# q's inverse norm multiplied into the scores in PSUM, scores on 64-row tiles, another order of calls, and full-height first maxima

### Which function is being tuned?

```python
def attn_layer(x, Wqkv, qs, ksc, Wo):            # 16 heads of 64, window 32, 1024 tokens
    q, k, v = jnp.split(x @ Wqkv, 3, -1)          # then split into heads
    q = l2norm(q) * qs                            # t / max(norm(t), 1e-12)
    k = l2norm(k) * ksc
    q = q * cos * scale + rotate_half(q) * sin * scale
    k = k * cos * inv + rotate_half(k) * sin * inv
    out = local_attention(q, k, v)                # each window of 32 sees itself and the one before
    return out @ Wo

def local_attention(q, k, v):
    sim = jnp.einsum('bhwie,bhwje->bhwij', bq, bk2) * QK_SCALE
    sim = jnp.where(mask, -jnp.finfo(sim.dtype).max, sim)
    attn = jax.nn.softmax(sim, -1)
    return jnp.einsum('bhwij,bhwje->bhwie', attn, bv2)
```

### What was edited?

q is no longer normalised ahead of its rotation: the raw q is rotated, and `scale_scores` multiplies its inverse norm into the masked scores in PSUM, ahead of the row maximum. The keys lose the zero blocks: a head's 64 rows make one product of 64 rows by 32 columns with 64 moving columns, and even and odd heads go to the two banks from the two halves of the array; `score` fills both in one call. One key copy per bank is left of two. The mask is placed by two 64-row products. The calls of all four compute engines are reordered. In the full attention the first round of maxima uses 128-row products from the ninth on.

```diff
     LATER = 2
+    NARROW = 8
...
-                if n >= 3:
+                if n >= 2:
...
                 sp.dma_start(bo[:, :], w["bo"]).then_inc(w_loaded, 16)
             sp.wait_ge(qx_zeroed, 1)
+            place_queries(0)
             place_queries(1)
             place_shift(0)
...
-                    pe.wait_ge(qx_placed[n % 2], 16 * GRP * (n // 2 + n % 2))
+                wide = n > 0 or i >= NARROW
+                if i == (0 if n else NARROW):
+                    pe.wait_ge(qx_placed[n % 2], 16 * GRP * (n // 2 + 1))
                 pe.wait_ge(slot_read, max(at - SLOT_BANKS + 1, 0))
-                q_rows = QX[:, n % 2, j] if n else QS[rows_of(j), qb, g]
-                k_rows = KS[:, kg] if n else KS[rows_of(j), kg]
+                q_rows = QX[:, n % 2, j] if wide else QS[rows_of(j), qb, g]
+                k_rows = KS[:, kg] if wide else KS[rows_of(j), kg]
                 mm = pe.matmul(bank[:, 0:width], q_rows[:, qt * P:(qt + 1) * P], k_rows[:, kh * CH:kh * CH + width],
                                start=True, stop=not diagonal)
...
-        W.k_t = sb("k_t", [P, HP, 2, WIN + 2 * P])
+        W.k_t = sb("k_t", [P, HP, WIN + 2 * P])
...
-        mask = sb("mask", [P, QT, 2 * WIN], BF16)
+        mask = sb("mask", [P, 2, 2 * WIN], BF16)
+        place = sb("place", [P, P], BF16)
...
-        rn = sb("rn", [P, 2, LH])
+        rn_q = sb("rn_q", [P, 2, LH])
+        rn_k = sb("rn_k", [P, LH])
...
-                def score(f):
+                def score():
...
-                        pe.wait_ge(consts_made, 2)
-                    pe.wait_ge(ex_ready, max(2 * (m - 1) + f + 1, 0))
-                    pe.matmul(pS[f][:, :], ident_b[:, :], bcast_mid(mask[:, m % NT, :], HP), start=True, stop=False, skip_group_check=True)
-                    for h in range(HP // 2):
+                        pe.wait_ge(consts_made, 3)
+                    pe.wait_ge(ex_ready, 2 * m)
+                    for f in range(2):
+                        rows = slice(f * LD, (f + 1) * LD)
+                        pe.matmul(pS[f][:, :], place[rows, :], bcast_mid(mask[rows, min(m % NT, 1), :], HP),
+                                  start=True, stop=False, skip_group_check=True)
+                    k0 = b * P
+                    for h in range(HP):
                         for w in range(NW):
-                            k0 = b * P + w * WIN
-                            mm = pe.matmul(pS[f][w * WIN:(w + 1) * WIN, h * P:(h + 1) * P],
-                                           q_t[:, 4 * f + h, w * WIN:(w + 1) * WIN], k_t[:, 4 * f + h, :, k0:k0 + 2 * WIN],
-                                           start=False, stop=True, skip_group_check=True)
+                            for f in range(2):
+                                rows = slice(f * LD, (f + 1) * LD)
+                                mm = pe.matmul(pS[f][w * WIN:(w + 1) * WIN, h * 2 * WIN:(h + 1) * 2 * WIN],
+                                               q_t[rows, h, w * WIN:(w + 1) * WIN],
+                                               k_t[rows, h, k0 + w * WIN:k0 + (w + 2) * WIN],
+                                               start=False, stop=True, skip_group_check=True)
                     mm.then_inc(sc_ready, 1)
...
                 project(0)
+                project(1)
                 shift(1, 2)
-                project(1)
+                out_project()
                 norm(2)
-                out_project()
                 weight_rows()
                 project(2)
                 project(3)
+                qk_rows(0)
                 mlp(0)
-                qk_rows(0)
-                norm(0)
+                project(4)
+                project(5)
                 mix(0)
-                project(4)
                 qk_rows(1)
                 mlp(1)
-                norm(1)
                 mix(1)
-                project(5)
-                score(0)
+                score()
+                norm(0)
                 mlp(2)
-                score(1)
                 mixed_rows()
                 mlp(3)
                 shift(0, 1)
+                norm(1)
             steps(body)

...
-                        act.wait_ge(qn_ready, max(2 * (n - 1) + side + 1, 0))
+                        if side:
+                            act.wait_ge(qn_ready, n)
+                        else:
+                            act.wait_ge(rot_s_ready, max(2 * (n - 1) + 1, 0))
+                            act.wait_ge(rot_c_ready, max(2 * (n - 1) + 1, 0))
...
-                        act.activation(k_t[:, :, :, 0:WIN].rearrange("p h c n -> p (h c) n"),
-                                       k_t[:, :, :, 2 * P:2 * P + WIN].rearrange("p h c n -> p (h c) n"), ACT.Copy).then_inc(prev_copied, 1)
+                        act.activation(k_t[:, :, 0:WIN], k_t[:, :, 2 * P:2 * P + WIN], ACT.Copy).then_inc(prev_copied, 1)
                     for f in range(2):
                         act.wait_ge(qk_t, 4 * m + 2 + f + 1)
-                        for c in range(2):
-                            mm = act.activation(k_t[c * LD:(c + 1) * LD, 4 * f:4 * f + 4, c, WIN + b * P:WIN + (b + 1) * P],
-                                                pT[f][c * LD:(c + 1) * LD, :].rearrange("p (h n) -> p h n", n=P), ACT.Copy)
-                        mm.then_inc(qk_evac, 1)
+                        act.activation(k_t[:, 4 * f:4 * f + 4, WIN + b * P:WIN + (b + 1) * P],
+                                       pT[f][:, :].rearrange("p (h n) -> p h n", n=P), ACT.Copy).then_inc(qk_evac, 1)
...
+                    act.wait_ge(ex_tr, 2 * m)
+                    act.activation(ex[:, f::2, :], pS[f][:, :].rearrange("p (h n) -> p h n", n=2 * WIN),
...
+                exponentials(1, 2)
                 read_chunk(0)
                 read_chunk(1)
-                exponentials(1, 2)
                 offset()
                 copy_weights()
                 read_chunk(2)
                 read_chunk(3)
                 gates(0)
                 copy_queries()
+                copy_keys()
+                high_weights()
+                gates(1)
+                gates(2)
+                read_chunk(4)
                 squares()
-                read_chunk(4)
-                copy_keys()
-                gates(1)
                 read_chunk(5)
-                gates(2)
                 copy_mixed()
                 exponentials(0, 1)
-                high_weights()
             steps(body)

...
+                        if side:
+                            pool.wait_ge(qn_ready, n)
+                        else:
+                            pool.wait_ge(scaled, max(2 * (n - 1), 0))
+                        rn = rn_k[:, :] if side else rn_q[:, n % 2]
+                        pool.tensor_tensor(rn, ssg[:, side], mhalf[:, :].to_broadcast([P, LH]), ALU.pow).then_inc(rn_ready, 1)
...
-                        pool.wait_ge(qn_ready, 2 * n + side + 1)
+                        if side:
+                            pool.wait_ge(qn_ready, n + 1)
+                        else:
+                            pool.wait_ge(proj_read, 6 * n + 2)
+                            if n == 0:
+                                pool.wait_ge(w_lo_ready, PIECES)
                         pool.wait_ge(rot_k_ready if side else rot_q_ready, n)
-                        pool.tensor_tensor(rot_c[:, side], qn[:, side], bcast_mid(tab_g[:, 0, side, :], LH),
+                        pool.tensor_tensor(rot_c[:, side], qn[:, 1] if side else raw[:, 0], bcast_mid(tab_g[:, 0, side, :], LH),
                                            ALU.mult).then_inc(rot_c_ready, 1)
...
                 inverse_norms(1)
+                rotate_cosine(0)
+                low_weights()
                 norm_power()
-                rotate_cosine(0)
                 rotate_queries()
-                low_weights()
                 rotate_cosine(1)
             steps(body)
...

-                def normalise(side):
+                def normalise_keys():

                     if on(0):
-                        dve.wait_ge(rn_ready, 2 * n + side + 1)
-                        dve.wait_ge(rot_c_ready, max(2 * (n - 1) + side + 1, 0))
-                        dve.tensor_tensor(qn[:, side], raw[:, side], bcast_last(rn[:, side], LD), ALU.mult).then_inc(qn_ready, 1)
+                        dve.wait_ge(rn_ready, 2 * n + 2)
+                        dve.wait_ge(rot_c_ready, 2 * n)
+                        dve.tensor_tensor(qn[:, 1], raw[:, 1], bcast_last(rn_k[:, :], LD), ALU.mult).then_inc(qn_ready, 1)
+
+                def scale_scores(f):
+
+
+                    if on(1):
+                        m = n - 1
+                        sc = pS[f][:, :].rearrange("p (h n) -> p h n", n=2 * WIN)
+                        dve.wait_ge(sc_ready, m + 1)
+                        dve.wait_ge(rn_ready, 2 * m + 1)
+                        dve.tensor_tensor(sc, sc, bcast_last(rn_q[:, m % 2, f::2], 2 * WIN), ALU.mult).then_inc(scaled, 1)

                 def rotate_sine(side):

```

(91 more changed lines are left out.)

2 lines of the change are left out of this document (removed).

### What did one profiled run look like?

The page is one execution under the profiler, slowest core; times in us unless marked ns, Lnnn a source line. Parts: engine busy times, 40 slices in busy tenths (PEclk is TensorE's granted clock), DMA queues, the critical chain, the costliest instruction groups (busy, mean ns, idle before and its releaser), DMA issues. The chain is left out here.

```text
span 1418.1 us, 32161 instructions; the slowest of 8 cores (1398.5 to 1418.1 us)
## 1 busy us (share of the span) xinstructions
PE 1299.7 (92%) x12187; PEld 868.8 (61%) x12187; DVE 1137.6 (80%) x1838; ACT 922.9 (65%) x1595; POOL 881.8 (62%) x456
## 2 busy tenths in 40 slices
PE   7999999758999999999999999999999997799954
PEld 5433333236777777777777777777777776444432
DVE  4977787079999999999999999999999994266336
ACT  3455566446777777777887787777777774224522
POOL 3223420079998899889988998899988880100011
PEclk7578899869999999999999999999999999569966
DMA  2000000062444445344544464444534332000000
GB/s 64 16 9 9 17 9 2 8 165 76 105 128 102 105 97 123 87 102 97 128 91 105 105 135 95 106 106 98 132 81 90 85 86 53 24 16 10 2 1 8
DMA packets 229224, 102.07 MB, mean 72 GB/s; under 512 B 210720, under 2 KB 214176, under 8 KB 228944
## 3 DMA queue, kind: packets, MB, share of 16 engines
q1 hardware_dynamic: 228880, 99.43, 30.3%
q0 software_dynamic: 192, 0.59, 0.1%
HBM read 71.41 MB, written 25.56 MB: 68 GB/s over the span
## 5 line engine op out<-in xcount | busy, mean ns | idle before, releaser
L1605 POOL TENSOR_TENSOR lt_rn<-lt_ssg,lt_mhalf 128x16 f32<-128x16 f32 x96 | 278.1, 2903 | 34.8 <-DVE lt_ssg L1705 32.2
L694 DVE TENSOR_REDUCE att_row_max<-att_pM 128x1 f32<-128x512 f32 (+1 forms) x352 | 215.2, 661 | 64.0 <-PE att_pM L483 40.6
L1613 POOL TENSOR_TENSOR lw_rot_c<-lw_qn,lt_tab_g 128x1024 f32<-128x1024 f32 x96 | 266.1, 2772 | 0.0
L621 ACT ACTIVATE att_PT<-att_pS 128x1024 f32<-128x1024 f32 (+3 forms) x192 | 166.5, 916 | 101.1 <-PE att_pS L568 63.2
L1723 DVE TENSOR_TENSOR lt_rot_s<-lw_qn,lt_tab_g 128x512 f32<-128x512 f32 x192 | 194.2, 1052 | 3.6
L643 POOL CAST att_shift_parts<-att_shift 16x128 fp32r<-16x128 f32 x12 | 3.4, 280 | 262.0 <-DVE att_shift L704 262.0
L1712 DVE TENSOR_TENSOR lw_qn<-lt_raw,lt_rn 128x1024 f32<-128x1024 f32 x96 | 156.9, 1635 | 0.3 <-POOL lt_rn L1605 0.3
L1271 PE MATMUL lt_pP<-lw_w_hi,lt_x_hi 128*128 128x512 f32 x288 | 146.6, 509 | 10.2 <-DVE lw_w_lo L1670 6.3
L1629 POOL TENSOR_TENSOR lt_rot_s<-lt_rot_s,lw_rot_c 128x1024 f32<-128x1024 f32 x48 | 140.6, 2929 | 7.4 <-DVE lt_rot_s L1723 0.6
L1697 DVE TENSOR_REDUCE lt_ss<-lt_sq 128x8 f32<-128x512 f32 x192 | 128.2, 668 | 10.0 <-ACT lt_sq L1462 8.6
L483 PE MATMUL att_pM<-att_KS,att_QX 128*128 128x512 f32 (+1 forms) x296 | 125.9, 496 | 3.6 <-DVE att_row_max L694 2.8
(11 more groups left out here) (288 smaller groups left out, 2710.0 us busy)
## 6 DMA issues: line engine op xcount, KB each, us to landing
lw_v_blk<-lt_v SPq DMA_DIRECT2D x384, 128.0 KB, 4.1
lt_v<-lt_v_sb SPq DMA_DIRECT2D x48, 512.0 KB, 4.7
lw_stage<-l_wqkv SPq DMA_DIRECT2D x30, 256.0 KB, 2.8
lw_w_o<-l_wo SPq DMA_DIRECT2D x6, 512.0 KB, 4.7
att_QX<-att_QS SPq DMA_DIRECT2D x40, 64.0 KB, 2.0
lw_w<-l_w SPq DMA_DIRECT2D x6, 341.0 KB, 4.8
lw_w<-l_w SPq DMA_DIRECT2D x6, 192.0 KB, 5.4
lw_qn<-l_wqkv SPq DMA_DIRECT2D x4, 256.0 KB, 3.9
```

What stands on the lines that cost most here:

```text
L621: act.activation(PT[:, (2 * i + h) % 4, :, c0:CH], pS[h][:, :, c0:CH], ACT.Exp).then_inc(exps, 1)
L694: dve.tensor_reduce(row_max[:, j * QSLOT + qt, kh:kh + 1], bank[:, 0:width], AX.X, ALU.max).then_inc(slot_read, 1)
L1605: pool.tensor_tensor(rn[:, side], ssg[:, side], mhalf[:, :].to_broadcast([P, LH]), ALU.pow).then_inc(rn_ready, 1)
L1613: pool.tensor_tensor(rot_c[:, side], qn[:, side], bcast_mid(tab_g[:, 0, side, :], LH), ALU.mult).then_inc(rot_c_ready, 1)
```

### How fast was the old version?

| | before |
|---|---|
| time, median of 3 runs (lowest, highest) | 1408.81 us (1408.46, 1410.3) |
| the profiled execution's own time | 1420.11 us |
| its span on the slowest core (core 4) | 1418.1 us |
| spans of the 8 cores | 1398.5 to 1418.1 us |
| busy over the span: PE, VectorE, ScalarE, GpSimd | 92%, 80%, 65%, 62% |

### Faster or slower?

The edit cost 4.2% of the run time.

The kernel became slower: a median of 1468.05 us (1463.25 to 1473.4) against 1408.63 us for the kernel before in the same runs, a ratio of 1.0421 (95% interval 1.0391 to 1.0451). The forecast was 1384 us with a range to 1416. Ratios in this document leave out disturbed executions, medians do not.

What follows compares the result with a forecast made beforehand. The prediction took PE (98% busy) and VectorE (94%) as joint bounds of the local transformer; both were to give about 0.5 us a tile, 48 x 0.5 = 24 us, for 1384 us, range 1355 to 1416.

Steps and rivals of the forecast that it cites:

- the exchange on VectorE: Local transformer, VectorE: q's normalisation (1.62 us a tile) traded for two score multiplications of 0.68 us, net saving 0.25 us, plus 0.2.
- The bound: Local transformer: PE (98% busy) and VectorE (94%) are nearly full, so both must get shorter for the period to shrink.
- PE's score batch: Both score calls on PE: 2.66 us becomes about 2.0 us if the array halves overlap, saving 0.6 us.
- The rival named in the forecast: PE's scores: halves do not overlap, 25 ns a record, 1.0 us a tile more, 1460 us; chance of slower 0.19.
- VectorE's sum: VectorE per tile: minus 1.62 us normalisation, plus two passes at 0.68 us, net 0.25 us saved, and 0.2 us added.
- minus 0.2 for less contention: VectorE: 0.2 us for the dropped normalisation being stretched beside GpSimd's and q's rotation no longer waiting for GpSimd's power.
- the forecast's 18.5: Local transformer's tile period: six projections make a tile, so 600 us hold 195/6 = 32.5 tiles of 18.5 us.
- The period: Local transformer's pipeline: the period shrinks as both full engines get shorter, each giving about 0.5 us a tile.
- The maxima: Full-height first maxima: they stay behind VectorE's reductions and are given 1 us.

### Why was the prediction wrong?

The forecast was 24 us faster, from a saving on both full engines at once. The kernel became 59 us slower. The main cause of the measured outcome is the two multiplications of the scores on VectorE: taking them alone out of the changed kernel, which leaves q's norm out, brings the ratio from 1.0421 to 1.0188 and gives back 30 us of the 56 us that the local transformer had become longer. Two steps of the forecast failed: the exchange on VectorE was priced as a saving of 0.45 us a tile and cost 0.37 us, and the period was taken to follow the work of the two full engines, with nothing put down for new waits.

The parts can be followed one by one, as times of the local transformer: 920 us before; 914 with q's normalisation left out; 945 with the two multiplications put in; 983 with the 64-row score tiles (and the first maxima, worth nothing alone) on top; 975 with the new order of calls, which is the change. So the multiplications cost some 30 us wherever q's normalisation is gone, and the tiles with the new order account for the rest of the loss. The tiles' 38 us depend on what stands beside them: put on the kernel before alone they cost 8.

**The bound.** The forecast took both PE (98%) and VectorE (94%) as limits, each of which had to shrink. As a condition this was right, and each of two runs shows one side of it. The 64-row tiles alone took PE to 93% and the time to 1.0057 of before. q's normalisation alone, left out, took VectorE to 85% and the time to 0.9941. Neither saving bought much while the other engine stayed full. But it was not enough: with the two multiplications taken out of the changed kernel VectorE had 16.23 us of work a tile and PE 17.10, both less than before (17.15 and 17.83), and a tile took 18.71 us where it had taken 18.20.

**PE's score batch.** Forecast: about 2.0 us after 2.66, if the two halves of the array overlap. Measured: 1.81 us, 128 records in 1.56 us. This step held, and saved more than forecast; with the tiles alone PE's work fell from 17.83 to 17.12 us a tile. The Trainium skill, "TensorEngine Tiling (Array Packing)", Key Properties, says that different tiles can run weight loads and products in parallel; this trace agrees, with 12 ns a record (1.56 us / 128), against 34 ns for the old records of twice the rows and twice the columns (1.08 us for 32), though no run separates the overlap from the smaller size of a record. The rival named in the forecast, halves that do not overlap and 25 ns a record, did not happen; its 1460 us lies near the result for another reason.

**VectorE's sum.** Forecast: minus 1.62 us for q's normalisation and minus 0.2 for less contention, plus two passes of 0.68, together 0.45 us less. This step failed, and first in the term that is dropped. The 1.62 us was the mean over q's and k's normalisations, and the forecast took the dropped one for one of the long ones. In the trace of before q's lasted 1.22 us in each of the 48 tiles; the long ones were k's, of 1.21 to 3.4 us. Two passes last 1.38 us, so by their own rows the exchange adds 0.16 us.

VectorE's time a tile can be worked out as its busy share over 500 to 1100 us times the period of a tile, taken from the first maximum of the first tile to that of the last, over 47 (18.20 us before; the forecast's 18.5 came from a count of projections, and its sum does not use it). The windows of the kernels before (core 4) and after (core 2), us busy of PE, its weight loads, VectorE, ScalarE and GpSimd, then granted clock, DMA share and GB/s:

```profile
500.00:1100.00 600.00, 587.76 (x6900) 459.42 (x6899) 565.55 (x866) 477.19 (x884) 536.51 (x235) 1.00 0.46 106
500.00:1100.00 600.00, 545.30 (x8213) 443.10 (x8213) 520.72 (x822) 392.72 (x751) 468.69 (x218) 0.92 0.42 98
```

It fell from 17.15 to 15.40 us with q's normalisation left out. That is 1.75 us, near the forecast's 1.82, but by luck: 1.22 were q's own, and the rest came as the rotations and normalisation that were left lasted less long. It rose from 17.15 to 19.19 us with the two passes added, 2.04 us where 1.36 was forecast, and from 15.40 to 17.52 us when they were added to the kernel without q's normalisation. Against the kernel before, this last kernel, with the old order and the old score tiles, has 0.37 us more where 0.45 less was forecast.

Why the passes cost more than they last is seen in how VectorE and GpSimd meet. A timeline of the kernel before, with two normalisations beside GpSimd:

```profile
704.11 2.91 POOL L1605 TENSOR_TENSOR lt_rn<-lt_ssg,lt_mhalf 128x16 f32<-128x16 f32 x1 [0.37 <-DVE lt_ssg L1705]
705.13 1.22 DVE L1712 TENSOR_TENSOR lw_qn<-lt_raw,lt_rn 128x1024 f32<-128x1024 f32 x1
...
707.65 1.22 DVE L1712 TENSOR_TENSOR lw_qn<-lt_raw,lt_rn 128x1024 f32<-128x1024 f32 x1
707.66 3.43 POOL L1613 TENSOR_TENSOR lw_rot_c<-lw_qn,lt_tab_g 128x1024 f32<-128x1024 f32 x1
...
724.50 2.83 POOL L1613 TENSOR_TENSOR lw_rot_c<-lw_qn,lt_tab_g 128x1024 f32<-128x1024 f32 x1
725.69 2.72 DVE L1712 TENSOR_TENSOR lw_qn<-lt_raw,lt_rn 128x1024 f32<-128x1024 f32 x1
```

A VectorE product of two tensors in SBUF takes 1.22 us when it starts first, and GpSimd's then takes 3.43 us, where its shortest was 2.35; when it starts in the middle of GpSimd's product, it ends 1.08 us after that one's end (728.41 after 727.33) and shows 2.72 us. The Trainium skill, "SBUF — State Buffer", section "SBUF: two separate sides", calls the port pair of the two engines an exclusive lock that the first to start holds for its whole instruction; the rows of the two products agree, while GpSimd's power in the first row held nothing up: the normalisation at 705.13 ran its 1.22 us inside it. The scaling passes, which read the scores in PSUM, last 0.68 to 0.70 us in every run. So a pass that is never held up still shifts what stands behind it, and where it cost most, k's rotation fell on GpSimd's products.

What that costs a tile can be estimated from the groups by line, as the time of normalisation and sine rotation above their undisturbed 1216 and 683 ns. Before, the normalisations last 1619 ns in the mean and the rotations 1029:

```profile
L1723 DVE TENSOR_TENSOR lt_rot_s<-lw_qn,lt_tab_g 128x512 f32<-128x512 f32 x132 | 130.4, 1029 | 2.4
```

So the estimate is 2 x (1619 - 1216) + 4 x (1029 - 683) = 2.19 us. The last two columns are VectorE's work and idle time on the profiled core:

| kernel | ratio to before | local transformer, us | stretched behind GpSimd, us a tile | VectorE busy, us a tile | VectorE idle, us a tile |
|---|---|---|---|---|---|
| before | 1 | 920 | 2.19 | 17.15 | 1.05 |
| q's normalisation left out | 0.9941 | 914 | 1.59 | 15.40 | 2.66 |
| 64-row tiles alone | 1.0057 | 928 | 2.30 | 17.30 | 1.05 |
| raw q and scaled scores alone | 1.0132 | 945 | 2.38 | 17.52 | 1.21 |
| the two passes alone, added | 1.056 | 995 | 3.36 | 19.19 | 0.67 |
| all of the arithmetic, old order | 1.0461 | 983 | 3.17 | 18.06 | 1.47 |
| the change as it is | 1.0421 | 975 | 1.91 | 17.11 | 2.61 |
| the change without the passes | 1.0188 | 945 | 2.43 | 16.23 | 2.48 |

In the old order the tiles cost 8 us alone, raw q with scaled scores 25, and both together 63. The 30 us beyond their sum go with 0.68 us a tile, 33 us over 48 tiles, of stretching beyond theirs. The rows agree in size; no run took that stretching away by itself, so that it is the cause is argued and not shown.

**The period.** The forecast let the period follow the work of PE and VectorE, and this failed in the kernel as changed. There VectorE had 17.11 us of work a tile, as much as before, and still a tile took 19.72 us on the profiled core: VectorE's idle time rose from 1.05 to 2.61 us a tile and PE's from 0.37 to 1.80. On the six faster cores the period was 19.3 to 19.4 us, VectorE's work 17.2 to 17.4, its idle time 2.0 to 2.3 and the stretching of the table above 2.1 to 2.2. For these waits the forecast had no term.

**The new order.** The forecast gave it no term of its own. With the old order of calls kept and all else changed the ratio was 1.0461 (1.0404 to 1.0518), so the order is not the cause of the loss; by the medians of the local transformer it gave back 8 us (983 to 975), though the intervals of the two ratios overlap. It does change the form of the loss: VectorE's stretching fell from 3.17 to 1.91 us a tile, and its idle time rose, from 45 to 79 us of 600 (34 before the change). On the two slower cores of the changed kernel, 2 and 3, the cast and the product that split the next tile lasted longer as well, by about 0.3 us a tile, which the column of stretching leaves out. The scores wait for k's normalisation, PE for the maximum, ScalarE for the shift, VectorE for the squares (44.3 us of 600 against 4.7). These waits move when they are attacked. With the exponential moved back behind the copies the squares' wait fell to 9.5 us and one of 26.9 us for the norm came up; with k's normalisation behind the maxima the normalisation fell to 1216 ns, and a wait of 46.1 us for the gates came up. The ratios were 1.0337 and 1.0439, so neither call is the cause of more than a small part.

**The maxima.** Forecast: 1 us. Alone on the kernel before: 0.9956, with an interval that holds 1.

**What stays open.** The change without the passes is still 1.9% slower than before, though both engines have less to do, and no run splits this between the tiles and the order. Why the tiles cost 38 us beside the scaling and 8 alone is not shown. Nor was the scaling tried on another engine, or the tiles together with a VectorE that has less to do.

### What carries over to other kernels?

Price an operation moved onto a nearly full engine by runs: here two passes that last 1.38 us cost 2.04 us of VectorE's time a tile, as the instructions behind them came to lie on another engine's products. Price an exchange as an exchange, with the operation that goes left out first: the same passes cost 76 us added to the kernel before and 31 us where q's normalisation was gone. Where two engines are both near 100%, a saving on one is worth what the other has to spare, here 5.5 us for 1.75 us in each of 48 tiles, while the addition on VectorE was paid in full (76 us for 66 us of passes). And a saving on both need not shorten the period: the changed kernel without the passes had less work than before on each and was still 1.9% slower. Before a mean is used as a price, split it by instance: the 1.62 us here was 1.22 for q in every tile and 1.21 to 3.4 for k.

### What did the runs show of the hardware that was not expected?

GpSimd's power over 128x16 elements lasts 2.9 us and did not hold up VectorE: in the kernel before a normalisation that started at 705.13 ran its undisturbed 1.22 us inside a power that lasted from 704.11 to 707.02. GpSimd's products of 128x1024 elements, 2.35 us at their shortest, did hold it up: a normalisation that started 1.19 us into one lasted 2.72 us.

TensorE's clock fell in a stretch where PE had waited. Windows of the kernel after, around one tile in which PE waited 2.67 us for VectorE's first maximum (the granted clock is the column behind POOL's instructions):

```profile
1004.00:1008.00 4.00, 3.67 (x168) 3.08 (x170) 3.54 (x8) 2.09 (x4) 4.00 (x3) 1.00 0.01 3
1008.00:1012.00 4.00, 1.74 (x33) 1.31 (x18) 3.96 (x3) 2.13 (x5) 4.00 (x2) 1.00 0.72 142
1012.00:1016.00 4.00, 3.59 (x12) 2.66 (x13) 2.92 (x6) 0.60 (x1) 2.31 (x3) 0.61 0.89 207
1016.00:1020.00 4.00, 4.00 (x32) 3.78 (x31) 1.89 (x5) 3.35 (x7) 3.83 (x3) 0.96 0.29 112
```

PE was 92% busy to 1008, was idle for over half of the next 4 us, and then had a granted clock of 0.61, a mix of 2.4 and 1.2 GHz, in the 4 us in which it placed the shifts and projected: the six products of the two projections take 0.63 to 0.77 us there, against means of 0.42 to 0.49 for these lines in this kernel. On cores 2 and 3, where the clock over 500 to 1100 us was 0.92, the local transformer took 992 and 990 us; on the other six, at 0.97 or 0.98, 972 to 978. Those two cores also lose more to waits and to the longer cast and product, so how much of the difference is the clock's is not shown. It did not make the loss: with k's normalisation moved behind the maxima the clock was 1.00 over the whole of 500 to 1100 us, and the kernel was no faster.
